# A decoder layer on one core: the near taps of a convolution as split fp32r products, its tap rows streamed from DRAM, and an opening by high parts

### What is the reference?

```python
def _L0_xattn_ref(k, v, q, ssm_kernel, D, head_dim):       # k = v = context, q = layernorm(x)
    ...
    kv = jnp.einsum('bhil,bhjl->bijhl', k_, v_)
    kv_f = jnp.fft.rfft(kv, n=fft_size)
    kernel_f = jnp.fft.rfft(ssm_kernel, n=fft_size)
    y = jnp.fft.irfft(kv_f * kernel_f, n=fft_size)[..., :L]
    out = y + kv * D[None, None, None, :, None]
    out = jnp.einsum('bijhl,bhil->bjhl', out, q_)
    ...
x = x + _L0_attn_ref(_layernorm(x, axis=-1), L0_attn_w_qkv, L0_attn_w_o)
x = x + _L0_xattn_ref(ctx_2048, ctx_2048, _layernorm(x, axis=-1), L0_xattn_ssm_kernel, L0_xattn_D, 8)
x = x + _L0_ffn_ref(_layernorm(x, axis=-1), L0_ffn_weight, L0_ffn_bias)
```

### What does the change do?

The product of the near block and `kv` is split: the near taps and `kv` each into a high fp32r part and a rest. A convolution is then three fp32r matmuls of 288 columns (high by high, low by high, high by low) over both chunks at once, and one float32 matmul of 144 columns for the far block, in place of three float32 matmuls of 144 columns. ScalarE forms the high part of `kv`, VectorE the rest, each into a ring of four. The taps no longer stay in SBUF: they are kept in DRAM in four parts (near high, near low, far, near whole), and 192 KB for each convolution come into a ring of four. Convolutions 0 and 9 of the last group, and the six of the tail, are still formed as three float32 matmuls. Convolution 2 of the first three groups moves from place (13, 1) to (14, 0). The gathers that write the Toeplitz rows to DRAM are now four, issued in heads 7 to 10 of the first group, in place of one in head 6. At the start, two matmuls on constants are gone, and the first projection forms the products of the high parts as soon as those are there, then those of the low parts.

```diff
@@ -53,7 +53,7 @@
...
     OWN = {(7, 0): ("ctx", 0), (8, 0): ("ctx", 1)}
-    for h, at in enumerate([(12, 2), (12, 3), (13, 1), (14, 2), (14, 3), (15, 0), (15, 1), (15, 3)]):
+    for h, at in enumerate([(12, 2), (12, 3), (14, 0), (14, 2), (14, 3), (15, 0), (15, 1), (15, 3)]):
         OWN[at] = ("conv", h)
...
@@ -63,6 +63,11 @@
     OWN_LAST = {(7, 0): ("ctx", 0), (8, 0): ("ctx", 1)}
     for h, at in enumerate([(12, 2), (12, 3), (13, 1), (14, 0), (14, 2), (14, 3), (15, 0), (15, 1), (15, 2), (15, 3)]):
         OWN_LAST[at] = ("conv", h)
+    PLAIN = (0, 9)
+    RING = 4
+    SPLIT = {(12, 0): (0,), (12, 1): (1,), (12, 2): (2,), (13, 2): (3, 4, 5), (14, 2): (6, 7), (15, 2): (8, 9)}
+    SPLIT_LAST = {(12, 1): (1,), (12, 2): (2,), (13, 2): (3, 4, 5), (14, 2): (6, 7, 8)}
+    SPLIT_FORMER = {(0, 2): (10, 11), (1, 2): (12, 13, 14), (2, 2): (15,)}
...
@@ -102,7 +124,9 @@
         one = sb("one", [1])
         one_r = sb("one_r", [1], FR)
         minus_half = sb("minus_half", [NB])
-        toeplitz = sb("toeplitz", [CH, 2 * P])
+        taps = sb("taps", [RING, 3, P], FR)
+        kv_hi = sb("kv_hi", [RING, KC, NB * TRI], FR)
+        kv_lo = sb("kv_lo", [RING, KC, NB * TRI], FR)
...
         arena = sb("arena", [2 * NB * DM + 4 * TOK])
         inputs = arena[:, 0:2 * NB * DM].rearrange("p (r b n) -> p r b n", r=2, b=NB)
         x_in, ctx_sb = inputs[:, 0], inputs[:, 1]
+        late_taps = arena[:, 0:2 * P * (CH - LATE)].rearrange("p (n m l) -> p n m l", m=2, l=P)
...
@@ -171,9 +196,11 @@
...
+        pad_hi, pad_lo = sb("pad_hi", [2 * P], FR), sb("pad_lo", [2 * P], FR)
+        split_dram = nc.dram_tensor("split_kernel", [2, CH, 2 * P], F32, kind="Internal")
...
-        rows_dram = nc.dram_tensor("toeplitz_rows", [P, CH, 2 * P], F32, kind="Internal")
+        rows_dram = nc.dram_tensor("toeplitz_rows", [P, CH, 4, P], F32, kind="Internal")
...
@@ -354,15 +384,35 @@
             def toeplitz_part(n):
 
                 if n == 0:
-                    sp.wait_ge(pad_ready, 1)
+                    sp.wait_ge(pad_split, 1)
                     sp.dma_start(pad_dram[:, :], pad_sb[0:CH, :]).then_inc(pad_stored, 16)
-                elif n == 1:
-                    sp.wait_ge(pad_stored, 16)
-                    sp.dma_start(rows_dram[:, :, :].rearrange("l h m -> h l m"),
-                                 bass.AP(pad_dram, P, [[3 * P, CH], [-1, P], [1, 2 * P]])).then_inc(rows_stored, 16)
+                    sp.dma_start(split_dram[0], pad_hi[0:CH, :].bitcast(F32)).then_inc(pad_stored, 16)
+                    sp.dma_start(split_dram[1], pad_lo[0:CH, :].bitcast(F32)).then_inc(pad_stored, 16)
+                    return
+                part = n - 1
+                if part == 0:
+                    sp.wait_ge(pad_stored, 48)
+                if part < 2:
+                    src = bass.AP(split_dram, P + part * CH * 2 * P, [[2 * P, CH], [-1, P], [1, P]])
                 else:
-                    sp.wait_ge(rows_stored, 16)
-                    sp.dma_start(toeplitz[:, :, :], rows_dram[:, :, :]).then_inc(toeplitz_loaded, 16)
+                    src = bass.AP(pad_dram, (4 - part) * P, [[3 * P, CH], [-1, P], [1, P]])
+                sp.dma_start(rows_dram[:, :, part].rearrange("l h m -> h l m"), src).then_inc(rows_stored, 16)
+
+            def load_taps(g, convs):
+
+                for n in convs:
+                    if g * CH + n >= RING:
+                        former = (g, n - RING) if n >= RING else (g - 1, n - RING + CH)
+                        sp.wait_ge(x_written, conv_turn(*former))
+                    parts = slice(2, 4) if g == LAST and n in PLAIN else slice(0, 3)
+                    o = taps[:, n % RING, 0:parts.stop - parts.start]
+                    sp.dma_start(o.rearrange("p m l -> p (m l)").bitcast(F32),
+                                 rows_dram[:, n, parts].rearrange("p m l -> p (m l)")).then_inc(taps_loaded[n % RING], 16)
+
+            def load_late_taps(convs):
+
+                sp.dma_start(late_taps[:, convs[0] - LATE:convs[-1] - LATE + 1],
+                             rows_dram[:, convs[0]:convs[-1] + 1, 2:4]).then_inc(late_taps_loaded, 16)
...
             def group(kind, g, last):
...
-                    if kind == "first" and h in (4, 6, 8):
-                        toeplitz_part(h // 2 - 2)
+                    if kind == "first" and 6 <= h < 11:
+                        toeplitz_part(h - 6)
+                    if kind != "first":
+                        load_taps(g - 1, {2: (11, 12), 3: (13, 14), 4: (15,)}.get(h, ()))
+                    if h == (12 if kind == "first" else 7):
+                        after(sp, rows_stored, 64 if kind == "first" else 0)
+                        load_taps(g, (0, 1, 2, 3))
+                    if h == 7 and last:
+                        load_late_taps((10, 11, 12, 13))
+                    if h == 9 and last:
+                        sp.wait_ge(x_written, bank_turn(kind, g, ("ctx", 1)))
+                        load_late_taps((14, 15))
+                    if h == 15 and not last:
+                        load_taps(g, (4, 5, 6))
...
                 if last:
-                    for h in (10, 11, 12, 14, 15):
-                        load_pair(h)
+                    load_pair(10)
+                    load_pair(11)
+                    load_pair(12)
+                    load_taps(g, (4, 5))
+                    load_pair(14)
+                    load_taps(g, (6, 7))
+                    load_pair(15)
                 if not last:
                     load_split(g + 1, 0)
+                    load_taps(g, (7, 8, 9))
                     load_split(g + 1, 1)
+                    load_taps(g, (10,))
                 if kind != "first":
                     sp.wait_ge(y_biased, 2 * g)
                     sp.wait_ge(ln_ready[2], 2 * g)
                     sp.dma_start(x2[:, :, :], x_dram[g]).then_inc(x2_loaded, 16)
+                    if last:
+                        load_taps(g, (8, 9))
...
+
+            def kv_high(g, n):
+
+                act.wait_ge(kv_ready, 4 * g + n // QH + 1)
+                if g * CH + n >= RING:
+                    former = (g, n - RING) if n >= RING else (g - 1, n - RING + CH)
+                    act.wait_ge(x_written, conv_turn(*former))
+                nc.scalar.activation(kv_hi[:, n % RING], kv[:, (n // QH) % 2, :, n % QH].rearrange("p c b t -> p c (b t)"),
+                                     ACT.Copy).then_inc(kv_hi_ready, 1)
+
+            def kv_highs(kind, g, t, place):
+
+                for of, n in splits(kind, g, t, place):
+                    kv_high(of, n)
...
@@ -616,14 +701,20 @@
                         probs_high(g, t - 2)
                     save_qk(g, t, 1)
                     read_bank(kind, g, (t, 1))
+                    kv_highs(kind, g, t, 0)
                     read_bank(kind, g, (t, 2))
+                    kv_highs(kind, g, t, 1)
                     if runs(kind, t - 1):
                         exps(g, t - 1)
                     if t == HEADS - 1 and not last:
                         xT_high(g + 1)
+                    kv_highs(kind, g, t, 2)
                     save_v(g, t)
                     if kind == "first" and t == 0:
                         prep_high(1)
+                    if kind == "first" and t == 2:
+                        act.wait_ge(pad_ready, 1)
+                        nc.scalar.activation(pad_hi[0:CH, :], pad_sb[0:CH, 0:2 * P], ACT.Copy).then_inc(pad_hi_ready, 1)
                     if kind == "first" and t % 2 == 1 and t // 2 + 2 < PAIRS:
...
+
+            def kv_low(g, n):
+
+                dve.wait_ge(kv_hi_ready, split_count(g, n))
+                nc.vector.tensor_tensor(kv_lo[:, n % RING], kv[:, (n // QH) % 2, :, n % QH].rearrange("p c b t -> p c (b t)"),
+                                        kv_hi[:, n % RING].bitcast(F32), ALU.subtract).then_inc(kv_lo_ready, 1)
+
+            def kv_lows(kind, g, t, place):
+
+                for of, n in splits(kind, g, t, place):
+                    kv_low(of, n)
 
             def prep_low(p):
 
@@ -910,11 +1012,18 @@
                     if runs(kind, t - 2):
                         probs_low(g, t - 2)
                     read_bank(kind, g, (t, 1))
+                    kv_lows(kind, g, t, 0)
                     if runs(kind, t - 1):
                         row_max(g, t - 1)
+                    kv_lows(kind, g, t, 1)
                     if t == HEADS - 1 and not last:
                         xT_low(g + 1)
                     read_bank(kind, g, (t, 2))
+                    kv_lows(kind, g, t, 2)
+                    if kind == "first" and t == 3:
+                        dve.wait_ge(pad_hi_ready, 1)
+                        nc.vector.tensor_tensor(pad_lo[0:CH, :], pad_sb[0:CH, 0:2 * P], pad_hi[0:CH, :].bitcast(F32),
+                                                ALU.subtract).then_inc(pad_split, 1)
                     if kind == "first":
```

(86 more changed lines are left out.)

### What did one profiled run look like?

How to read it: one execution, slowest core, us unless ns; L and a number is a source line. 1 busy time by engine, 2 the same in 40 slices (tenths; PEclk the granted TensorE clock), 3 DMA queues, 4 the chain that set the end, 5 groups by cost and what they waited for, 6 DMA issues and landing times.

```text
span 549.2 us, 9828 instructions
## 1 busy us (share of the span) xinstructions
PE 542.5 (99%) x3457; PEld 487.3 (89%) x3457; DVE 386.6 (70%) x722; ACT 331.6 (60%) x972; POOL 133.3 (24%) x199
## 2 busy tenths in 40 slices
PE   8999999999999999999999999999999999999997
PEld 6888888898888888889888888899988889999996
DVE  5688666664767888654486899764457788863787
ACT  3777666666656665556566665655665666555623
POOL 4543385242110003523020002612201000352201
PEclk9999999999999999999999999999999999999999
DMA  7999473213122232116112232123212214225001
GB/s 244 287 341 353 140 217 137 78 38 116 40 78 77 99 95 77 40 39 192 64 53 78 77 116 78 38 78 115 78 40 78 76 39 145 89 78 154 0 2 39
DMA packets 46562, 57.70 MB, mean 105 GB/s; under 512 B 3473, under 2 KB 31537, under 8 KB 46385
## 3 DMA queue, kind: packets, MB, share of 16 engines
q1 hardware_dynamic: 46512, 57.07, 32.0%
HBM read 46.55 MB, written 12.61 MB: 108 GB/s over the span
## 4 chain that ended last, share of the span: by engine, by line
PE 92%; DVE 4%; ACT 2%; issue 1%; DMA 1%; POOL 0%; DVEq 0%; ACTq 0%
PE bank_s L1175 10%; PE bank_q L1089 5%; PE bank_v L1089 5%; PE bank_q L1087 5%; PE bank_o L1087 5%; PE bank_o L1089 5%; PE bank_v L1087 5%; PE bank_q L1088 5%; PE bank_o L1088 5%; PE bank_v L1088 5%; PE bank_k L1087 5%; PE bank_k L1089 5%; PE bank_k L1088 5%; PE bank_x L1253 3%; PE bank_c L1184 3%; PE bank_c L1186 3%
## 5 line engine op out<-in xcount | busy, mean ns | idle before, releaser
L461 POOL TENSOR_TENSOR shared<-ctx_T 128x256 f32<-128x256 f32 (+7 forms) x128 | 67.5, 562 | 230.4 <-DVE ln L813 161.6
L551 ACT ACTIVATE probs<-bank_s,neg_max 128x128 f32<-128x128 f32 x256 | 90.7, 369 | 53.7 <-DVE neg_max L758 53.6
L782 DVE TENSOR_TENSOR v_sb<-bank_c,v_sb 128x512 f32<-128x512 f32 x64 | 44.2, 691 | 61.3 <-PE bank_c L1186 60.1
L774 DVE TENSOR_TENSOR probs_lo<-probs,probs_hi 128x512 fp32r<-128x512 f32 x64 | 50.6, 790 | 35.3 <-ACT probs_hi L559 35.1
L1087 PE MATMUL bank_o<-wo_hi,vals_hi 128*128 128x256 f32 x252 | 71.1, 282 | 0.0
L1089 PE MATMUL bank_o<-wo_hi,vals_lo 128*128 128x256 f32 x252 | 70.6, 280 | 0.0
L1088 PE MATMUL bank_o<-wo_lo,vals_hi 128*128 128x256 f32 x252 | 70.6, 280 | 0.0
L569 ACT ACTIVATE vals_hi<-v_sb 128x512 fp32r<-128x512 f32 x63 | 39.7, 630 | 48.4 <-DVE v_sb L782 48.4
L1175 PEld LDWEIGHTS bank_s<-arena 128*128 128x128 f32 x512 | 65.3, 191 | 3.0
L1175 PE MATMUL bank_s<-arena 128*128 128x128 f32 x512 | 67.4, 274 | 0.0
L758 DVE TENSOR_REDUCE neg_max<-bank_s 128x4 f32<-128x512 f32 x64 | 44.1, 689 | 30.6 <-PE bank_s L1175 29.7
(11 more groups left out here) (214 smaller groups left out, 1271.6 us busy)
## 6 DMA issues: line engine op xcount, KB each, us to landing
w_hi<-split_weights SPq DMA_DIRECT2D x52, 256.0 KB, 2.6
w_lo<-split_weights SPq DMA_DIRECT2D x52, 256.0 KB, 2.9
w_raw<-in_L_attn_w_qkv SPq DMA_DIRECT2D x32, 128.0 KB, 3.5
split_weights<-w_hi SPq DMA_DIRECT2D x16, 256.0 KB, 2.9
split_weights<-w_lo SPq DMA_DIRECT2D x16, 256.0 KB, 4.1
arena<-in_x SPq DMA_DIRECT2D x8, 256.0 KB, 4.2
shared<-in_L_attn_w_qkv SPq DMA_DIRECT2D x8, 256.0 KB, 4.1
shared<-in_L_attn_w_o SPq DMA_DIRECT2D x8, 256.0 KB, 4.8
```

The costliest lines, as they stand in the source:

```text
L461: last = nc.gpsimd.tensor_tensor(o, k_i, k_j, ALU.mult)
L551: last = nc.scalar.activation(probs[:, b], bank_s[:, b * SEQ:(b + 1) * SEQ], ACT.Exp, bias=neg_max[:, h % 2, b:b + 1], accum_out=row_sum[: ...
L774: nc.vector.tensor_tensor(probs_lo[:, h % 2], probs[:, :, :], probs_hi[:, h % 2].bitcast(F32), ALU.subtract).then_inc(probs_lo_ready, 1)
L782: nc.vector.tensor_tensor(v, bank_c[:, :], v, ALU.mult).then_inc(vals_ready, 1)
```

### What were the times without the change?

| what | before |
|---|---|
| median of 3 runs | 550.8 us (550.7 to 550.82) |
| the profiled execution's own time, its span | 550.96 us, 549.2 us |
| TensorE busy | 542.5 us (99%) |
| VectorE busy | 386.6 us (70%) |
| ScalarE busy | 331.6 us (60%) |
| GpSimd busy | 133.3 us (24%) |
| granted TensorE clock | 1.00 of full |
| ScalarE copy of one convolution, 128x288, 58 of them | mean 412 ns |
| DMA | 57.70 MB, mean 105 GB/s |

### What did the forecast say?

TensorE was taken to bound the kernel, busy 134.93 of 135 us. From 550.8 us, 5.0 for convolutions and 0.4 for the opening came off, 0.4 for stalls went on: 545.8, rounded to 545.6 us, range 544.5 to 548.3 us.

### Did it help?

About level: a run takes 0.36% more time than it did.

The changed kernel took 552.87 us (median of 8 runs, 552.01 to 554.11), the kernel before 550.81 us in the same comparison. The ratio is 1.0036 with a 95% interval of 1.0021 to 1.005: slower by about 2 us, where 545.6 us had been forecast.

What follows compares the result with a forecast made beforehand.

Steps and rivals of the forecast that it cites:

- the price of a convolution: On TensorE, one split convolution takes 0.40 + 0.24 = 0.64 us in place of 0.73 us, saving 0.09 us each.
- the 5.0 us counted: TensorE time saved over the whole kernel, from 56 split convolutions of 64 at 0.09 us each.
- 56 copies on ScalarE and 56 subtractions on VectorE ... into 38 us or more of free time: Added work on ScalarE and VectorE, some 6 us each per group of 16, claimed to fit their free time.
- 0.4 us allowed for stalls: Small stalls expected where two or three high parts stand ahead of the exponentials of one head; 0.4 us added.
- The rival that was named: Convolutions wait for taps or low parts in each head, 0.12 us and more at each of 56; near 553 us; slower 0.06.
- The opening: 0.4 us counted: At the kernel's start, two fewer warming products and high parts not waiting for low ones were to save 0.4 us.
- the 6% for slower: Chance given to the whole kernel becoming slower, 0.06, beside 0.86 for faster and 0.08 for within 0.2%.
- the last 0.2 us of the forecast: Rounding of the whole kernel's forecast time, from the sum of 545.8 us down to 545.6 us.

### Why was the prediction wrong?

**What held: the price of a convolution.** The prediction read 0.73 us for three float32 products of 144 columns and worked out 0.64 us for three fp32r products of 288 columns and one float32 product. 0.64 us was measured from start to start. TensorE's busy time fell from 542.5 to 537.8 us; 0.4 us of this are the two products on constants, as the new opening alone shows (542.1 us), so 4.3 us are left for the 5.0 us counted. That is a rough check, since three profiled runs with the same products read 537.2 to 538.6 us. With this work on TensorE, all tap transfers and the new opening, but the high and low parts formed for only four convolutions, the kernel took 546.58 us against 550.46 us of the kernel before: 3.9 us faster, with the wait of 1.0 us for one of these four still in it. The Trainium skill, FP8 and Floating Point Precision, section TensorE Precision Notes, says that true float32 makes four passes through the array; the trace agrees in proportion, 0.24 us for 144 float32 columns beside 0.23 us for 512 fp32r columns, which is 3.7 times as much for a column.

**The step that failed: "56 copies on ScalarE and 56 subtractions on VectorE ... into 38 us or more of free time", with 0.4 us allowed for stalls.** The step took the free time of the two engines as a sum over 135 us, and that much was there: in such a stretch of the changed kernel VectorE was 99.47 us busy after 97.33, ScalarE 86.59 after 81.91. What counts is where in the list of its engine a new instruction stands, and what TensorE asks for next. The 56 subtractions were 25 us of work on VectorE, but the engine also stood still for 43 us ahead of them, waiting for ScalarE's copies, with all later work in its list behind them. TensorE's stalls were not 0.4 us but 6.6 us of idle time ahead of the split convolutions; with a wait of 1.1 us near the opening they account, within 0.5 us, for the rise of its idle time from 6.7 to 13.9 us. These stalls are the main cause of the slower kernel: 6.2 of the 7.3 us by which the forecast missed. With the copies and subtractions of all but four convolutions left out, and TensorE's work unchanged, 6.3 us went (552.87 to 546.58 us) and the idle time was back at 6.4 us; the 1.1 us near the opening were absent from that profiled execution too, which the left-out work does not explain.

The waits are of three kinds:

- *Too little work in between.* The high part of the first convolution of a group stands behind the copy of k on ScalarE (0.5 us), and its low part behind that: 0.44 and 0.47 us one after the other, where TensorE has only 1.05 us of scores to do. 0.7 to 1.0 us idle in three groups. With that convolution formed as three float32 products the kernel took 550.48 us, 2.4 us less. Three convolutions made the difference between slower and same.
- *A list blocked by a late input.* At some places VectorE's next instruction is a subtraction whose high part comes only behind the exponentials on ScalarE. VectorE idles 1.3 to 1.9 us, and behind it waits the reading of the bank that TensorE wants to write. 0.8 us at the third convolution of each middle group, 1.7 us at the seventh of the first. With these subtractions moved into the next head, behind the low part of the values, all three waits (3.4 us) vanished, though convolution 2 stayed at the place (14, 0) to which the change had moved it, and the kernel took 551.42 us. That is only 1.45 us less than 552.87 us, since waits of 0.3 to 0.5 us (1.8 us together) arose at five other places.
- *The last group* has 0.8 us at its third convolution for a VectorE subtraction of the layer normalisation that reads the bank late. The trace shows the same pattern as in the second kind: some 5 us earlier VectorE stands still for 1.27 us, for this convolution's high part behind the exponentials, and all that follows in its list is late. With the copies and subtractions of all but four convolutions left out the wait is gone; no run moves this one alone.

**The rival that was named** was a slower kernel by waits "for taps or for its low parts in each of its heads", ending near 553 us. The time came out there, but that is in part luck: it came by seven waits of 0.7 to 1.7 us and not by 56 of 0.12 us, and only three of the seven end with a low part; the other four end with a bank that VectorE or ScalarE reads late. The taps had no measurable share: with the taps of four convolutions used for all, 10.5 MB less moved, it took 553.11 us.

**The opening: 0.4 us counted, neither shown nor excluded.** The first projection starts at 8.54 us in place of 9.18 us, and the first product of v 0.86 us earlier, more than was counted. The opening alone on the kernel before gave 550.53 against 550.59 us, with an interval that holds both no gain and the 0.4 us. In one profiled execution the lead was kept to the end, in that of the changed kernel it was gone at 24 us, when one VectorE subtraction took 1.76 us beside a GpSimd one. Which of the two is the usual case stays open. The expectation, held before that run, that the lead is given back there was wrong for it.

**The range, 544.5 to 548.3 us, and the 6% for slower** rested on the same step, and the last 0.2 us of the forecast, 545.8 us rounded down to 545.6 us, on none. TensorE had no slack to lend (134.93 of 135 us busy before), so its waits went nearly one for one into the time: with the subtractions moved, 3.4 us of waits went and 1.8 us came, and 1.45 us were won.

### What carries over to other kernels?

Moving work from a full engine to half-idle ones is paid in latency at fixed places, not in busy time: for every new instruction, look at the one ahead of it in its engine's list, at what that waits for, and at how much work the full engine still has before it asks. Where the chain is longer than that work (here 1.6 us from the end of the projection of k to the first product of the convolution, against 1.05 us of scores), that one piece may stay in its old form; here this cost 0.09 us of TensorE's time each and still made the kernel 0.8 us faster each. A position in an in-order list that was free before may stand in front of an operand that frees a bank, so check the first use behind it as well.

### What did the runs show of the hardware?

A VectorE subtraction of 128x512 (`probs_lo`) takes 0.69 us when GpSimd is idle: 42 of 64 in the changed kernel, all at 0.68 or 0.69 us. The 22 that overlapped a GpSimd elementwise instruction had a median of 0.91 us, up to 1.76. The six other profiled kernels show the same: 0.69 us at most alone, a median of 0.91 to 1.0 us beside GpSimd. Whether the VectorE one is stretched goes by which starts first: in the changed kernel the 16 subtractions that found a GpSimd instruction under way took 0.77 to 1.76 us, and the six during which one started kept 0.69 us. With the taps of four convolutions used for all, the subtraction of the first head started 0.06 us ahead of GpSimd's and took 0.69 us, and the GpSimd one 1.77 us, where it had taken 1.28 us in the changed kernel. The Trainium skill, GPSIMD Engine Reference, section Architecture, says that GpSimd's read and write ports of SBUF are shared with VectorE; the stretched durations agree with it, though no run here separates that from another shared resource. For a kernel near its limit this makes single waits come and go between executions: the wait of 1.1 us before the column sums of the first head was there in one execution of the six profiled kernels that have the new opening; the other five show at most 0.23 us.
